# Where the head outputs are scaled out of PSUM in the first graph-attention layer: two rounds later or in the same round

## The chip, the cores and the metric

The kernel runs on one core of a Trainium2 chip. The metric is the device time of one execution in microseconds (us). The core's engines work side by side and wait for each other by semaphores: TensorE (PE, matmuls), VectorE (DVE), ScalarE (ACT), GpSimd (POOL), and SyncE (SP), which issues most of the DMA transfers. Each engine takes its own instructions in the order in which they are written.

## The reference, cut to what matters

The whole computation is a chain of four small graph networks over 256 nodes of 768 features, with a normalisation after each. The change lies in the third of them, in the first of its two attention layers, which has four heads of 192 features. For node n, heads h and the three relations r:

```python
xr = jnp.einsum('nd,rdf->rnf', x, W)
oi = xr[etype, dst]
oj = xr[etype, src]
qi = oi @ q
kj = oj @ k
alpha = jax.nn.leaky_relu(qi + kj, NEG_SLOPE)
m = jax.ops.segment_max(alpha, dst, num_segments=n_nodes)
e = jnp.exp(alpha - m[dst])
z = jax.ops.segment_sum(e, dst, num_segments=n_nodes)
a = e / (z[dst] + EPS)
msg = (a[:, :, None] * oj.reshape(-1, heads, out_ch)).reshape(-1, heads * out_ch)
out = jax.ops.segment_sum(msg, dst, num_segments=n_nodes)
return out + b
```

The kernel does this with dense matrices: for each head and each half of 128 destination nodes it forms 128 x 768 scores (three relations by 256 sources), takes exponentials, multiplies them with a matrix of edge counts, and multiplies the result with the rows `xr`.

## The kernel before, in words

The kernel is one program written engine by engine, with a hand-written order and a semaphore for every hand-over. The attention layer `l = 0` runs 2 x 4 = 8 units `u` (four heads times two halves of the nodes). A unit passes through these steps:

1. ACT `scores(u)` (L1184): three activations that add the query's part to the key's part, into `SC[u % 2]`.
2. DVE `row_max(u)` (L1608, L1610): the leaky slope, then a masked reduction over 768 columns that gives the row's extremum and signals `max_ready`.
3. ACT exponential (L1202) into `EX[u % 2]`, signals `exp_done`.
4. DVE multiplication with the edge counts and row sum (L1638; below called the product of u), signals `p_ready`; then the reciprocal of the sum (L1641).
5. PE `turn_probs(u)` (L822): six transposes of 128 x 128, after `p_ready`. ACT copies them out of PSUM (L1192).
6. PE `weighted_sum(u)` (L836): six matmuls of fp32 (the trace records each as two), 192 columns wide, into PSUM bank `u % 2`, signals `att_sum`.
7. DVE `head_out(u)` (L1618): reads that bank, multiplies by the reciprocal, adds the bias, writes the head's 192 columns of `hN`, signals `evicted`. `weighted_sum(u + 2)`, which writes the same bank, waits for it.

PE's loop is written as turn_probs(i), in the rounds i = 0 and i = 2 also the spreading of another head's keys (L812), and then weighted_sum(i - 1). So on PE the weighted sum of a unit comes only after the transposes of the unit that follows it. ACT's loop is scores(u + 1), exponential(u), copy of the turned unit u - 1. DVE's loop is row_max(u + 1), head_out(u - 2) from u = 2 on, product(u), reciprocal(u). After the loop DVE does head_out(6), the activation function `elu` of one half of the nodes, head_out(7) and the `elu` of the other; PE then transposes `hN`, and the second attention layer (`l = 1`, one head) begins with the long run of matmuls of L784. `keep_busy` (L416) issues PE matmuls whose results nobody reads.

The helper `then` (L1300) lets the next DVE instruction wait until the one it wraps is complete. Most of the trace's span, before and behind this layer, is other stages that the change doesn't touch.

Of the kernel before, what the change touches and what calls it, by code (L numbers as in the profile page):

```python
# [84 lines left out]
def build(nc, A):  # L85
    with ExitStack() as ctx:
# [1210 lines left out]
        def _(dve):  # L1297
            steps = [0]

            def then(ins):  # L1300
                steps[0] += 1
                ins.then_inc(dve_step, 1)
                dve.wait_ge(dve_step, steps[0])
# [128 lines left out]
            for g in range(2):  # L1432
# [15 lines left out]
                for c in range(STEPS):  # L1448
                    u, h, i = c // UB, c // QUADS % 2, c % QUADS
# [104 lines left out]
            def third_lo(w):  # L1554

                n, q = divmod(w, 3)
                dve.wait_ge(wt_hi, w + 1)
                V.tensor_tensor(WT[1][w % 2][:], W[n % 2][:, :, q * THIRD:(q + 1) * THIRD], WT[0][w % 2][:].bitcast(F32),  # L1558
                                ALU.subtract).then_inc(wt_ready, 1)
                if q == 2:  # L1560
                    dve.wait_ge(wt_ready, w + 1)
                    dve.sem_inc(w_used, 1)

            def rows_lo_turned(l):

                for i in range(3):
                    dve.wait_ge(ts_hi, 3 * l + i + 1)
                    V.tensor_tensor(TS[1][:, 2 * i:2 * i + 2, :], PS[:, 4 * l + i, :].rearrange("p (k n) -> p k n", k=2),  # L1568
                                    TS[0][:, 2 * i:2 * i + 2, :].bitcast(F32), ALU.subtract).then_inc(ts_ready, 1)
# [10 lines left out]
            for l, (H, bias) in enumerate(((HEADS1, 2), (1, 3))):  # L1580
                if l == 1:
                    rows_lo_turned(1)

                order = [2, 3, 4, 5, 6, "r0", 7, 8, "r1", 9, "r2", 10]
                for x in order:
                    if isinstance(x, int):
                        if 9 * l + x < 18:
                            third_lo(9 * l + x)
                        continue
                    r = int(x[1])  # L1590
                    for j in range(3 * r, 3 * r + 3):
                        if j == 7:
                            continue
                        k = 2 * j % KC
                        dve.wait_ge(xr_turned, l * 9 + j + 1)
                        V.tensor_copy(XT[:, r, k:k + 2, :], PS[:, 6 + j % 2, :].rearrange("p (k n) -> p k n", k=2)
                                      ).then_inc(xrT_copied, 1)
                    if r == 1 and l == 1:
                        then(V.tensor_tensor(xN[:], xN[:], biasN[:, bias, :].unsqueeze(1).to_broadcast([P, NT, FEAT]), ALU.add))
                dve.wait_ge(qk_done, l + 1)  # L1600
                V.tensor_scalar(qkN[:, :, :, 0:2 * H], PS[:, 3, 0:NT * R3 * 2 * H].rearrange("p (t r h) -> p t r h", t=NT, r=R3),
                                -1.0, None, ALU.mult).then_inc(qkn_copied, 1)

                def row_max(u):

                    c = u % 8
                    dve.wait_ge(score_done, u + 1)
                    then(V.scalar_tensor_tensor(out=SC[u % 2], in0=SC[u % 2], scalar=SLOPE, in1=SC[u % 2],  # L1608
                                                op0=ALU.mult, op1=ALU.min))
                    V.tensor_tensor_reduce(SC[u % 2], NM[:, (u - u0) % NT, :], SC[u % 2], 1.0, 3e38, ALU.add, ALU.min,  # L1610
                                           nmax[:, c:c + 1]).then_inc(max_ready, 1)

                def head_out(u):

                    h, t = divmod(u, NT)
                    cols = slice(h * (FEAT // H), (h + 1) * (FEAT // H))
                    dve.wait_ge(att_sum, u + 1)
                    V.scalar_tensor_tensor(out=hN[:, t, cols], in0=PS[:, u % 2, 0:FEAT // H], scalar=zinv[:, u:u + 1],  # L1618
                                           in1=biasN[:, bias, cols], op0=ALU.mult, op1=ALU.add).then_inc(evicted, 1)

                def elu(t):

                    flat = lambda a: a.rearrange("p a b -> p (a b)")
                    dve.wait_ge(evicted, 2 * H - 1 + t)
                    V.tensor_scalar(flat(MT[0][:, 3 * t:3 * t + 3, :]), hN[:, t, :], 0.0, None, ALU.min).then_inc(elu_min, 1)
                    then(V.tensor_scalar(hN[:, t, :], hN[:, t, :], 0.0, -1.0, ALU.max, ALU.add))
                    dve.wait_ge(elu_exp, t + 1)
                    V.tensor_tensor(hN[:, t, :], hN[:, t, :], flat(xT[:, 3 * t:3 * t + 3, :]), ALU.add).then_inc(att_done, 1)

                row_max(u0)  # L1630
                for u in range(u0, u0 + 2 * H):
                    if u + 1 < u0 + 2 * H:
                        row_max(u + 1)
                    if l == 0 and u >= 2:
                        head_out(u - 2)
                    dve.wait_ge(exp_done, u + 1)
                    c = u % 8
                    V.tensor_tensor_reduce(EX[u % 2], EX[u % 2], CN[:, (u - u0) % NT, :], 1.0, 1e-16, ALU.mult, ALU.add,  # L1638
                                           zsum[:, c:c + 1]).then_inc(p_ready, 1)
                    dve.wait_ge(p_ready, u + 1)  # L1640
                    then(V.reciprocal(zinv[:, c:c + 1], zsum[:, c:c + 1]))  # L1641
                if l == 0:
                    head_out(2 * H - 2)
                    elu(0)
                    head_out(2 * H - 1)
                    elu(1)
                else:
                    for t in range(NT):
                        for part in range(2):
                            dve.wait_ge(att_sum, u0 + 2 * t + part + 1)  # L1650
                            xv = xN[:, t, part * HALF:(part + 1) * HALF]
                            then(V.scalar_tensor_tensor(out=xv, in0=PS[:, 2 * t + part, 0:HALF], scalar=zinv[:, t:t + 1], in1=xv,
                                                        op0=ALU.mult, op1=ALU.add))
                            ins = V.bn_stats(stats[:, t, part, :], xv)
                    then(ins)
                u0 += 2 * H
# [163 lines left out]
```

## Time and profile before

| | us |
|---|---|
| median of 3 runs | 1174.87 |
| lowest and highest | 1174.24, 1179.64 |
| the profiled execution's own time | 1174.24 |
| its span in the profile | 1172.5 |
| PE busy in the span | 1108.9 (95%) |
| DVE busy | 742.5 (63%) |
| ACT busy | 553.8 (47%) |
| mean granted TensorE clock | 0.981 of full speed |

The span is what the trace shows from the first to the last instruction; the time of the run is 1.7 us longer. Busy shares are means over many stages with different limits, so they don't say what the one stage at 655 to 693 us is bound by.
### The profile page before, as it was taken

What the parts mean: (1) busy time and instruction counts of PE and PEld (TensorE: products, weight loads), DVE (VectorE), ACT (ScalarE), POOL (GpSimd) and SP (SyncE); (2) the same over time, 40 slices, a digit from 0 to 9 for tenths busy, and PEclk for the clock granted to TensorE, in tenths of its full rate; (3) what the DMA queues carried; (4) which work ended last, traced back from release to release, by engine and by line L of the source; (5) the groups of instructions that cost most, each with busy time, mean ns of one, the idle gap of its engine ahead of it and who ended that gap; (6) DMA issues with size and microseconds to landing.
All of it is one profiled execution on the core that took longest, in us unless ns stands there. A gap on an engine that the chain in (4) does not pass through costs nothing.

```text
span 1172.5 us, 17457 instructions
## 1 busy us (share of the span) xinstructions
PE 1108.9 (95%) x7386; PEld 915.0 (78%) x7386; DVE 742.5 (63%) x1056; ACT 553.8 (47%) x590; POOL 132.1 (11%) x84
## 2 busy tenths in 40 slices
PE   7999998999899999998999789999999999999987
PEld 5888886444699965447699779867999999999984
DVE  6953444888743158885354654245888888888862
ACT  0221015888433268882233534124666666666630
POOL 2100001555100025550000000000000000000000
PEclk9999999999999999999999999699999999999998
DMA  8143246211044371211324004404877777777730
GB/s 285 22 161 140 81 120 212 72 57 55 1 162 162 123 227 55 57 54 30 113 102 160 1 1 162 157 1 160 282 245 242 243 242 244 242 243 244 248 115 27
DMA packets 82210, 162.70 MB, mean 139 GB/s; under 512 B 4050, under 2 KB 60142, under 8 KB 81838
## 3 DMA queue, kind: packets, MB, share of 16 engines
q1 hardware_dynamic: 80736, 151.86, 38.8%
q0 software_dynamic: 1392, 9.66, 3.1%
q8 instruction: 61, 1.00, 0.3%
q14 instruction: 21, 0.17, 0.0%
HBM read 157.86 MB, written 0.80 MB: 135 GB/s over the span
## 4 chain that ended last, share of the span: by engine, by line
PE 75%; DVE 13%; ACT 6%; issue 4%; POOL 1%; DVEq 0%; ACTq 0%; POOLq 0%
PE PS L917 12%; PE PS L440 11%; PE PS L784 7%; PE PS L666 6%; PE PS L497 5%; PE PS L575 4%; PE PS L682 4%; PE PS L427 4%; DVE Wlo L1667 3%; PE PS L931 3%; PE PS L900 3%; PE PS L509 3%; ACT Whi L1225 3%; PE PS L836 2%; DVE PRD L1459 2%
## 5 line engine op out<-in xcount | busy, mean ns | idle before, releaser
L1667 DVE TENSOR_TENSOR Wlo<-W,Whi 128x2304 fp32r<-128x2304 f32 x68 | 173.7, 2556 | 43.3 <-ACT Whi L1225 43.2
L1225 ACT CAST Whi<-W 128x2304 fp32r<-128x2304 f32 x68 | 144.4, 2126 | 0.0
L917 PE MATMUL PS<-Whi,Mhi 128*128 128x384 f32 x408 | 139.6, 342 | 3.4 <-DVE Mlo L1696 3.4
L917 PE MATMUL PS<-Wlo,Mhi 128*128 128x384 f32 x408 | 136.6, 335 | 0.0
L917 PE MATMUL PS<-Whi,Mlo 128*128 128x384 f32 x408 | 136.5, 335 | 0.0
L401 POOL TENSOR_TENSOR PRDP<-arena 128x1024 f32<-128x1024 f32 x48 | 114.5, 2386 | 119.5 <-PE PS L682 89.0
L666 PE MATMUL PS<-QH,SEL 128*128 128x512 f32 x384 | 117.1, 427 | 10.1 <-DVE PRD L1459 3.9
L666 PEld LDWEIGHTS PS<-QH,SEL 128*128 128x128 f32 x384 | 65.6, 190 | 61.0 <-DVE PRD L1459 22.9
L1092 ACT ACTIVATE arena<-PS 128x1024 f32<-128x1024 f32 x96 | 98.4, 1025 | 28.1 <-PE PS L666 28.1
L1092 ACT ACTIVATE PS<-PS 128x1024 f32<-128x1024 f32 x96 | 98.1, 1022 | 0.0
L917 PEld LDWEIGHTS PS<-Whi,Mhi 128*128 128x128 f32 x408 | 76.7, 188 | 8.2 <-DVE Mlo L1696 8.2
L917 PEld LDWEIGHTS PS<-Whi,Mlo 128*128 128x128 f32 x408 | 76.8, 188 | 0.0
L917 PEld LDWEIGHTS PS<-Wlo,Mhi 128*128 128x128 f32 x408 | 76.6, 188 | 0.0
L1459 DVE TENSOR_TENSOR PRD<-PS,arena 128x1024 f32<-128x1024 f32 x48 | 58.5, 1218 | 13.9 <-ACT PS L1092 13.9
L1459 DVE TENSOR_TENSOR arena<-PS,arena 128x1024 f32<-128x1024 f32 x48 | 58.5, 1218 | 12.8 <-ACT PS L1092 12.8
L1237 ACT CAST Mhi<-PS 128x512 fp32r<-128x512 f32 x51 | 30.0, 589 | 76.8 <-PE PS L900 76.8
L784 PE MATMUL PS<-WThi,Thi 128*128 128x256 f32 x216 | 61.6, 285 | 0.6 <-DVE Tlo L1568 0.6
L784 PE MATMUL PS<-WTlo,Thi 128*128 128x256 f32 x216 | 61.1, 283 | 0.0
L784 PE MATMUL PS<-WThi,Tlo 128*128 128x256 f32 x216 | 61.1, 283 | 0.0
L1558 DVE TENSOR_TENSOR WTlo<-W,WThi 128x1536 fp32r<-128x1536 f32 x18 | 31.6, 1756 | 35.4 <-ACT WThi L1142 35.3
L900 PE MATMUL PS<-BB,Xhi 128*128 128x256 f32 x204 | 52.0, 289 | 0.5 <-DVE Mlo L1696 0.5
L900 PE MATMUL PS<-BB,Xlo 128*128 128x256 f32 x204 | 50.5, 281 | 0.0
(260 smaller groups left out, 2244.0 us busy)
## 6 DMA issues: line engine op xcount, KB each, us to landing
W<-in_L_rel SPq DMA_DIRECT2D x68, 1152.0 KB, 5.7
W<-in_W_rel SPq DMA_DIRECT2D x6, 2304.0 KB, 8.7
W<-in_W SPq DMA_DIRECT2D x6, 2304.0 KB, 8.5
arena<-in_qU SPq DMA_DIRECT2D x96, 128.0 KB, 2.6
W<-in_WqT SPq DMA_DIRECT2D x4, 2304.0 KB, 8.6
W<-in_W_root SPq DMA_DIRECT2D x2, 2304.0 KB, 13.3
W<-in_WgT SPq DMA_DIRECT2D x2, 2304.0 KB, 8.2
QH<-QH POOLq DMA_DIRECT2D x2, 1536.0 KB, 9.9
```

The lines of the kernel that those rows point to most:

```text
L401: nc.gpsimd.tensor_tensor(PRDP[k % 2], SIGP, QD[h], ALU.mult).then_inc(pool_prod, 1)
L427: mm = pe.matmul(PS[:, bank + 2 * t + h, 0:HALF], T[:, k, t * P:(t + 1) * P], Wm[:, k, h * HALF:(h + 1) * HALF], start=first and k == 0, s ...
L440: mm = pe.matmul(PS[:, bank + m // 2, (m % 2) * NODES:(m % 2 + 1) * NODES], Wm[:, k, m * P:(m + 1) * P], T[:, k, :], start=first and k == ...
L497: mm = pe.matmul(out, T[:, k, t * P:(t + 1) * P], Wm[:, k, q * THIRD:(q + 1) * THIRD], start=first and k == 0 and at % 2 == 0, stop=last a ...
L666: mm = pe.matmul(PS[:, 2 * (c % 3) + b // 2, :], SEL[:, i, :], QH[h][:, u, b:b + 2, :].rearrange("p b f -> p (b f)"), start=True, stop=True)
L784: mm = pe.matmul(PS[:, bank + at // 2, (at % 2) * THIRD:(at % 2 + 1) * THIRD], TS[a][:, k, t * P:(t + 1) * P], WT[b][w % 2][:, k, :], star ...
L900: mm = pe.matmul(PS[:, 6 + i % 2, kk * NODES:(kk + 1) * NODES], XS[part][:, t, k * P:(k + 1) * P], BB[:, t * NODES:(t + 1) * NODES], start ...
L917: mm = pe.matmul(PS[:, 4 + s % 2, 0:HALF], MS[a][mb][:, k, j * P:(j + 1) * P], WS[b][w % 3][:, k, :], start=n == 0, stop=n == 17)
L1092: nc.scalar.activation(out, sums, ACT.Sigmoid).then_inc(attn_done, 1)
L1225: nc.scalar.copy(WS[0][w % 3][:], W[(FIRST34 + r) % 2][:, :, q * HALF:(q + 1) * HALF]).then_inc(w_hi, 1)
L1459: V.tensor_tensor(PRD[k % 4], sig, QD[h], ALU.mult).then_inc(prod_done, 1)
L1667: V.tensor_tensor(WS[1][w % 3][:], W[(FIRST34 + r) % 2][:, :, q * HALF:(q + 1) * HALF], WS[0][w % 3][:].bitcast(F32), ALU.subtract).then_i ...
```

## The change

`head_out(u - 2)` stood ahead of the product of u. Now `head_out(u - 1)` stands behind the reciprocal of u. The loop's last turn so also does head_out(6), and the call behind the loop goes. No instruction is added or dropped, and only DVE's order differs; the second attention layer has no head_out and is the same.

```diff
                 for u in range(u0, u0 + 2 * H):
                     if u + 1 < u0 + 2 * H:
                         row_max(u + 1)
-                    if l == 0 and u >= 2:
-                        head_out(u - 2)
                     dve.wait_ge(exp_done, u + 1)
                     c = u % 8
                     V.tensor_tensor_reduce(EX[u % 2], EX[u % 2], CN[:, (u - u0) % NT, :], 1.0, 1e-16, ALU.mult, ALU.add,
                                            zsum[:, c:c + 1]).then_inc(p_ready, 1)
                     dve.wait_ge(p_ready, u + 1)
                     then(V.reciprocal(zinv[:, c:c + 1], zsum[:, c:c + 1]))
+                    if l == 0 and u:
+                        head_out(u - 1)
                 if l == 0:
-                    head_out(2 * H - 2)
                     elu(0)
                     head_out(2 * H - 1)
                     elu(1)
```

On DVE, in the middle of the loop, this stood in a row from one head_out to the next (L1608 and L1610 are row_max, L1618 is head_out, L1638 the product, L1641 the reciprocal):

```order
L1618 SCALAR_TENSOR_TENSOR hN<-PS,zinv,biasN 128x192 [waits att_sum]
L1638 ISA arena,zsum<-arena,selmem 128x768 [waits exp_done]
L1638 ISA zsum 128x1
L1641 RECIPROCAL zinv<-zsum 128x1 [waits p_ready]
L1608 SCALAR_TENSOR_TENSOR arena<-arena 128x768 [waits score_done,dve_step]
L1610 ISA arena,nmax<-selmem,arena 128x768 [waits dve_step]
L1610 ISA nmax 128x1
```

Now it is this, with the product at L1636 and the reciprocal at L1639:

```order
L1618 SCALAR_TENSOR_TENSOR hN<-PS,zinv,biasN 128x192 [waits att_sum,dve_step]
L1608 SCALAR_TENSOR_TENSOR arena<-arena 128x768 [waits score_done]
L1610 ISA arena,nmax<-selmem,arena 128x768 [waits dve_step]
L1610 ISA nmax 128x1
L1636 ISA arena,zsum<-arena,selmem 128x768 [waits exp_done]
L1636 ISA zsum 128x1
L1639 RECIPROCAL zinv<-zsum 128x1 [waits p_ready]
```

The head_out has moved from between row_max and the product to between the reciprocal and the next row_max, and it is the head_out of a unit one later.

At the loop's end, DVE's order was:

```order
L1618 SCALAR_TENSOR_TENSOR hN<-PS,zinv,biasN 128x192 [waits att_sum]
L1638 ISA arena,zsum<-arena,selmem 128x768 [waits exp_done]
L1638 ISA zsum 128x1
L1641 RECIPROCAL zinv<-zsum 128x1 [waits p_ready]
L1618 SCALAR_TENSOR_TENSOR hN<-PS,zinv,biasN 128x192 [waits att_sum,dve_step]
L1638 ISA arena,zsum<-arena,selmem 128x768 [waits exp_done]
L1638 ISA zsum 128x1
L1641 RECIPROCAL zinv<-zsum 128x1 [waits p_ready]
L1618 SCALAR_TENSOR_TENSOR hN<-PS,zinv,biasN 128x192 [waits att_sum,dve_step]
L1625 TENSOR_SCALAR MT_50<-hN 128x768 [waits evicted]
```

and is now:

```order
L1636 ISA arena,zsum<-arena,selmem 128x768 [waits exp_done]
L1636 ISA zsum 128x1
L1639 RECIPROCAL zinv<-zsum 128x1 [waits p_ready]
L1618 SCALAR_TENSOR_TENSOR hN<-PS,zinv,biasN 128x192 [waits att_sum,dve_step]
L1636 ISA arena,zsum<-arena,selmem 128x768 [waits exp_done]
L1636 ISA zsum 128x1
L1639 RECIPROCAL zinv<-zsum 128x1 [waits p_ready]
L1618 SCALAR_TENSOR_TENSOR hN<-PS,zinv,biasN 128x192 [waits att_sum,dve_step]
L1625 TENSOR_SCALAR MT_50<-hN 128x768 [waits evicted]
```

Behind the last row_max the two orders are the same: head_out(5), product(7), head_out(6), `elu`. On ACT, POOL and SP no row moves, and none on PE, where the same middle stretch reads so before and now (L822 are the transposes of a unit, L836 the weighted sum of the unit before it, L812 the spreading of a head's keys):

```order
L822 MATMUL PS<-ident,arena 128x128 x6
L836 MATMUL PS<-arena 128x192 x6
L822 MATMUL PS<-ident,arena 128x128 x6
L812 MATMUL PS<-ident,qkN 128x128 x6
L836 MATMUL PS<-arena 128x192 x6
L822 MATMUL PS<-ident,arena 128x128 x6
L836 MATMUL PS<-arena 128x192 x6
```

Every weighted sum still stands behind the transposes of the next unit.

## Rows read from the trace of the kernel before

**Rows 1.** The page: span, busy times, and shares of the chain.
```profile
span 1172.5 us, 17457 instructions
PE 1108.9 (95%) x7386; PEld 915.0 (78%) x7386; DVE 742.5 (63%) x1056; ACT 553.8 (47%) x590; POOL 132.1 (11%) x84
...
PE 75%; DVE 13%; ACT 6%; issue 4%; POOL 1%; DVEq 0%; ACTq 0%; POOLq 0%
```

**Rows 2.** Windows: the eight units, and the second layer behind them.
```profile
core 0: us, PE busy (x) PEld busy (x) DVE busy (x) ACT busy (x) POOL busy (x), PEclk, DMA share, GB/s
655.63:692.61 36.98, 25.29 (x168) 23.04 (x169) 25.15 (x55) 19.37 (x34) 0.00 (x0) 1.00 0.00 1
...
697.84:757.53 59.69, 57.95 (x432) 56.58 (x432) 20.43 (x19) 15.12 (x12) 0.60 (x1) 0.88 0.44 157
```

**Rows 3.** Chain, one round: start us, us, what (xcount).
```profile
668.40 0.42 DVE hN L1618
668.82 0.86 DVE arena L1638
...
669.74 0.88 PE PS L822 x6
670.62 1.97 PE PS L836 x12
...
672.61 0.42 DVE hN L1618
```

**Rows 4.** DVE timeline, same round: start, us, instruction, idle before and releaser.
```profile
668.73 0.95 DVE L1638 CUSTOM_DVE_ANT_0 arena<-arena,selmem 128x768 f32<-128x768 f32 x1
...
669.72 0.17 DVE L1641 RECIPROCAL zinv<-zsum 128x1 f32<-128x1 f32 x1
669.92 0.96 DVE L1608 SCALAR_TENSOR_TENSOR arena<-arena 128x768 f32<-128x768 f32 x1
670.91 0.96 DVE L1610 CUSTOM_DVE_ANT_0 arena<-selmem,arena 128x768 f32<-128x768 f32 x1
671.80 0.08 DVE L1610 DVE_READ_ACCUMULATOR2_ANT nmax<- 128x1 f32 x1
672.61 0.42 DVE L1618 SCALAR_TENSOR_TENSOR hN<-PS,zinv,biasN 128x192 f32<-128x192 f32 x1 [0.73 <-PE PS L836]
```

**Rows 5.** Waits, 654 to 692 us: total, times, longest.
```profile
DVE hN L1618 <- PE PS L836: 10.6, 7, 2.8
PE PS L822 <- DVE zsum L1638: 10.5, 8, 1.5
```

**Rows 6.** PE timeline: a wait between two rounds.
```profile
673.96 0.88 PE L822 MATMUL PS<-ident,arena 128*128 128x128 f32 x6 [1.39 <-DVE zsum L1638]
```

**Rows 7.** PE timeline: twelve transposes behind a short and behind a long gap.
```profile
788.64 1.53 PE L526 MATMUL PS<-ident,xN 128*128 128x128 f32 x12 [0.90 <-DVE xN L1531]
...
1139.72 2.82 PE L526 MATMUL PS<-ident,hN 128*128 128x128 f32 x12 [2.49 <-DVE hN L1772]
```

**Rows 8.** Windows around two falls of the granted clock, columns as in Rows 2.
```profile
195.00:197.00 2.00, 0.33 (x2) 0.00 (x0) 2.00 (x2) 2.00 (x3) 0.44 (x1) 1.00 1.03 418
197.00:199.00 2.00, 1.91 (x4) 1.15 (x4) 1.26 (x2) 0.98 (x2) 1.93 (x1) 0.53 1.03 415
199.00:201.00 2.00, 2.00 (x18) 0.82 (x18) 1.61 (x2) 1.27 (x2) 0.00 (x0) 0.61 0.13 48
...
1137.00:1139.00 2.00, 0.23 (x2) 0.00 (x0) 1.73 (x2) 0.00 (x0) 0.00 (x0) 1.00 0.03 8
1139.00:1141.00 2.00, 1.28 (x6) 1.28 (x7) 0.09 (x1) 0.00 (x0) 0.00 (x0) 0.55 0.03 8
1141.00:1143.00 2.00, 1.54 (x8) 1.14 (x6) 0.42 (x1) 0.42 (x1) 0.00 (x0) 0.59 0.00 0
```

**Rows 9.** Waits of PE, 696 to 756 us, behind the stage.
```profile
PE PS L768 <- DVE arena L1596: 0.8, 1, 0.8
PE PS L784 <- DVE Tlo L1568: 0.3, 1, 0.3
```

## The prediction

> **What bounds the kernel now.** I read the page first: PE is busy for 1108.9 us of a span of 1172.5 us and the chain of waits lies on it for 75% [rows 1]. That is a mean, and the change is in one stage, so the windows come next: over the eight units of the first attention layer, 655.63 to 692.61 us, PE is busy for only 25.29 of 36.98 us, DVE for 25.15 and ACT for 19.37, at full clock [rows 2]. No engine fills this stage; it must be a loop of engines that wait for each other. The waits say of which: head_out waited for the weighted sums seven times, 10.6 us in all, and PE's transposes for the product eight times, 10.5 us [rows 5]. The chain gives the loop in order [rows 3]: head_out 0.42, product 0.86, transposes of unit u 0.88, weighted sum of u - 1 1.97, next head_out. These are 4.13 us, and with some 0.08 us of hand-over they make the round from 668.40 to 672.61, 4.21 us. PE therefore idles for 1.39 us between its rounds [rows 6].
>
> The DVE timeline shows what is not in that loop [rows 4]. Behind the product DVE does the reciprocal and then row_max of the unit after next, whose two long instructions start at 669.92 and 670.91 and whose accumulator is read at 671.80: 1.88 us from start to end. All of it lies beside PE's 2.85 us of transposes and weighted sum, and DVE then still idles for 0.73 us before head_out can start. So row_max is free of cost now because it stands between the product, which releases PE, and the head_out, which waits for PE.
>
> **The change part by part.** No instruction is added or removed; the eight head_outs stay at 0.42 us. What counts is who stands behind a head_out that waits.
>
> The semaphores and PE's order decide when head_out(u - 1) may run. PE writes weighted sum(u - 1) behind the transposes of u, and these wait for the product of u. In the changed order head_out(u - 1) stands right behind product(u) and its reciprocal, so it is reached when PE has just begun those 2.85 us of work. DVE must sit idle for nearly all of them; behind it in DVE's row stand row_max(u + 2) and product(u + 1). Nothing of DVE is left that could run in that time except the 0.17 us reciprocal. The loop becomes: product, transposes, weighted sum, head_out, row_max, product. It is the old loop with row_max put in series.
>
> Price of one such round: the 1.88 us of row_max [rows 4]. I assume that behind head_out the next instruction starts as it did before, 0.33 us after it (668.40 to 668.73); were it held until the 0.42 us are over, a round would cost 0.1 us more, 0.5 us in all, which goes into the range. Number of rounds: row_max(0), (1) and (2) run ahead of the first head_out as before. Row_max(3) to row_max(7) now each stand behind a head_out, which makes five. Behind the last row_max the order is unchanged. Sum: 5 x 1.88 = 9.4 us.
>
> What else might gain or be late. The bank of PSUM is freed earlier in DVE's order, but the PE rows name no wait for a head_out, only for the product, so this gives nothing. ACT: the scores and exponential of a unit run one round ahead of their use. The exponential of u + 1 waits for row_max(u + 1), which now ends just ahead of product(u); ACT has the whole PE part of that round for its work, and product(u + 1) needs it a round later. ACT's copy of the turned unit stands behind that exponential, and the weighted sum that reads the copy is also a round away. I take both at 0; the bounds are 0 and, if a copy or an exponential of about 0.9 us were exposed in every round, 4.5 us, against which the 1.9 us longer round speaks. The spreading of a head's keys in round 2 lies on PE in both versions.
>
> Second part: TensorE's clock. PE's idle gap between rounds grows from 1.39 to 1.39 + 1.88 = 3.27 us, five times, with 2.85 us of work between. In this stage the trace has a granted clock of 1.00 throughout [rows 2], but with the short gaps. Behind the one later gap that is nearest in size, 2.49 us, twelve transposes took 2.82 us; behind a gap of 0.90 us the same twelve took 1.53 [rows 7]. The windows show why: PE was busy for 0.23 us of 1137 to 1139, and the next two windows stand at 0.55 and 0.59 of full speed, that is mostly at 1.2 GHz instead of 2.4. The same at 195 to 197 us, 0.33 us busy, then 0.53 and 0.61 [rows 8]. The five new gaps are all longer than either. So I expect that the clock falls in them.
>
> Cost of one fall: if PE has work throughout, 2 x (1 - 0.53) + 2 x (1 - 0.61) = 1.7 us, and from the other pair 2 x (0.45 + 0.41) = 1.7 as well. If part of the low stretch falls into idle time it costs less. If the clock doesn't come back before the next gap, the whole PE part of a round is done at half speed, which adds 2.85 us. The bounds are therefore 0 and 5 x 2.85 = 14.3 us. I take four falls at 1.7 us, 6.8 us, near one fall for each gap, since each gap is longer than the two after which the rows show one.
>
> The Trainium skill, "TensorE: Matmul & The Clock Gate", section "HAM oscillation — how this bites in real kernels", describes a loop of short bursts of matmuls with waits between them in which every burst starts at the low clock. By it the sum would be near the upper bound, 9.4 + 14.3 us. The trace agrees with its direction [rows 7, 8], though the stage before, with its gaps of 1.39 us, held full speed.
>
> Behind the stage nothing takes the shift back: from 697.84 to 757.53 us PE is busy for 57.95 of 59.69 us [rows 2], and its waits there are 0.8 and 0.3 us, on DVE and none on a transfer [rows 9]. That work starts later by as much as the stage ends later.
>
> Sum against the profiled execution: 1174.24 (span 1172.5 and 1.7 around it) + 9.4 + 6.8 = 1190.4. The median before is 0.6 us above that run, so I say 1191.
>
> **The rivals.**
> - The clock holds in spite of the gaps. For it: PE does work in every round, and the stage held 1.00 before. Against it: rows 7 and 8. Then the stage lengthens by 9.4 us alone: 1184.
> - The clock is low for all five rounds and doesn't recover between them. For it: 3.27 us idle against 2.85 us of work. Against it: at half speed PE's part of a round grows to 5.7 us of unbroken work, and at 199 to 201 the rows show the clock returning under unbroken work. 9.4 + 14.3 = 23.7: 1198.
> - Faster: the product is no longer queued behind a waiting head_out. In the old order product(u) starts only after a wait of 0.73 us and the 0.33 us of head_out. If head_out(u - 1) found its weighted sum ready, both would leave the loop, in six rounds: 6 x 1.06 = 6.4 us, 1168.5. It is decided by whether weighted sum(u - 1) is done when the reciprocal(u) is. PE's order puts it 2.85 us behind product(u), which speaks against it plainly.
> - The stage is longer, but the time isn't, because a transfer or another wait behind it was going to end last anyway: within 0.5% of 1175. Rows 9 speak against it; there is no such wait to take up 9 us.
>
> **How the numbers follow.** Clock falls in part: 0.67. Clock holds: 0.13. Low throughout: 0.15. Faster: 0.02. Shift absorbed: 0.03. The forecast is that of the likeliest, 1191. The range reaches from the case without a fall, 1184, to the case of all rounds low, 1198; with half of each edge case inside and the absorbed ones outside it holds some 8 in 10. Faster by over 0.5% (5.9 us, about what a measurement of this kernel can tell from no change) is 0.02, within it 0.03, slower 0.95, since even the case without any fall is 9.4 us or 0.8% longer.
>
> **What would show it.** In the profile of the changed kernel the wait of head_out on the weighted sum should come six or more times at about 2.6 us each, some 18 us in total instead of 10.6. The chain should have row_max, L1608 and L1610, in every round between head_out and the product. The start of one head_out to the next should be 6.1 us at full clock and up to 8.9 at the low one. PE's wait for the product should rise from 1.4 to 3.3 us in five rounds. The windows of the stage should have granted clocks below 1.00, and single transposes and sums twice as long there. The stage from the first product to the end of the last weighted sum should be 14 to 19 us longer, and the stages behind it as long as before. The prediction is wrong if the chain doesn't pass through row_max, if the clock stays at 1.00 (then 1184), or if the later matmul stages take back what this one loses.

## The result and the profile after

| | before | after |
|---|---|---|
| median (runs) | 1174.95 us (4) | 1196.78 us (4) |
| lowest and highest | 1174.24, 1179.64 | 1193.0, 1197.6 |
| profiled execution, its span | 1174.24, 1172.5 | 1195.51, 1193.8 |
| mean granted clock | 0.981 | 0.971 |

The changed kernel is slower: ratio 1.0157, 95% interval 1.0137 to 1.0179. The forecast was 1191 with a range of 1184 to 1198. In 17 further executions on record, the profiled one among them, the changed kernel took 1190.96 to 1196.82 us, all of them longer than any of the kernel before.

Two windows of each trace place the loss. The first runs from the first transposes of the eight units to the first transposes of `hN`; the second from the first matmul of L784 behind it to the end of the span. Of the kernel before (columns as in [rows 2]):

```profile
656.91:692.61 35.70, 25.29 (x168) 23.04 (x169) 23.91 (x51) 18.09 (x31) 0.00 (x0) 1.00 0.00 1
697.84:1172.50 474.66, 453.49 (x2818) 416.86 (x2818) 323.02 (x452) 238.09 (x236) 0.60 (x1) 0.97 0.58 191
```

The same two windows of the changed kernel:

```profile
656.92:713.16 56.24, 36.07 (x168) 33.40 (x169) 23.48 (x51) 18.56 (x31) 0.00 (x0) 0.76 0.00 0
718.39:1193.80 475.41, 453.62 (x2818) 416.46 (x2818) 323.08 (x452) 238.32 (x236) 0.61 (x1) 0.97 0.58 191
```

The stage grew from 35.70 to 56.24 us, by 20.54 of the 21.3 us of span. It starts at the same moment, and behind it the span differs by 0.75 us. The same 168 matmuls are busy for 36.07 instead of 25.29 us, and the clock of the stage is 0.76 instead of 1.00: beside the longer wait the matmuls themselves became slower, by 10.78 us in all.

The waits of the changed kernel, 654 to 713 us, answer to [rows 5]:

```profile
DVE hN L1618 <- PE PS L836: 31.7, 7, 6.8
ACT arena L1202 <- DVE nmax L1610: 21.4, 6, 5.8
PE PS L822 <- DVE zsum L1636: 20.2, 8, 3.3
```

The chain of waits through one round shows both parts (start, us, what; it answers to [rows 3]):

```profile
673.01 0.03 issue
673.04 0.02 DVEq L1617
673.06 0.06 issue
673.11 0.42 DVE hN L1618
673.53 0.88 DVE arena L1608
...
674.43 0.96 DVE arena L1610
...
675.40 0.87 DVE arena L1636
...
676.33 1.54 PE PS L822 x6
677.88 3.85 PE PS L836 x12
...
681.83 0.42 DVE hN L1618
```

Row_max, L1608 and L1610, now stands between head_out and the product. The six transposes take 1.54 us instead of 0.88 and the weighted sum 3.85 instead of 1.97. The head_out starts 0.10 us behind the end of the sum, where it was 0.03; it now waits for two semaphores instead of one, and the chain shows a sequencer step that was not there. The kernel before has the same step and 0.09 to 0.10 us ahead of its last two head_outs, which also wait for two.

PE's timeline has the five gaps, and behind them one that stayed short (in brackets the idle time and what ended it; [rows 6] had 1.39):

```profile
666.16 1.54 PE L822 MATMUL PS<-ident,arena 128*128 128x128 f32 x6 [3.34 <-DVE zsum L1636]
...
676.33 1.54 PE L822 MATMUL PS<-ident,arena 128*128 128x128 f32 x6 [3.33 <-DVE zsum L1636]
...
685.05 1.28 PE L822 MATMUL PS<-ident,arena 128*128 128x128 f32 x6 [3.33 <-DVE zsum L1636]
...
692.89 1.54 PE L822 MATMUL PS<-ident,arena 128*128 128x128 f32 x6 [3.33 <-DVE zsum L1636]
...
700.36 1.54 PE L822 MATMUL PS<-ident,arena 128*128 128x128 f32 x6 [3.33 <-DVE zsum L1636]
...
707.21 0.88 PE L822 MATMUL PS<-ident,arena 128*128 128x128 f32 x6 [1.46 <-DVE zsum L1636]
```

And the windows of the first of them show the clock going down while PE idles and coming back while it works (they answer to [rows 8]):

```profile
664.00:666.00 2.00, 0.00 (x0) 0.00 (x0) 1.97 (x4) 0.74 (x1) 0.00 (x0) 0.72 0.00 0
666.00:668.00 2.00, 1.84 (x9) 1.84 (x10) 0.27 (x3) 0.46 (x2) 0.00 (x0) 0.50 0.00 0
668.00:670.00 2.00, 2.00 (x11) 2.00 (x11) 0.00 (x0) 1.65 (x4) 0.00 (x0) 0.50 0.01 4
670.00:672.00 2.00, 2.00 (x9) 2.00 (x8) 0.00 (x0) 0.00 (x0) 0.00 (x0) 0.57 0.00 0
672.00:674.00 2.00, 1.00 (x7) 0.70 (x5) 0.89 (x2) 0.00 (x0) 0.00 (x0) 1.00 0.00 0
```

In the third of the five rounds the clock fell later. It stood at 1.00 to the end of the gap and fell some 0.3 us into the transposes, which began at 685.05; that is why they took 1.28 us and not 1.54:

```profile
684.80:685.00 0.20, 0.00 (x0) 0.00 (x0) 0.19 (x2) 0.20 (x1) 0.00 (x0) 1.00 0.00 0
685.20:685.40 0.20, 0.20 (x3) 0.20 (x3) 0.00 (x0) 0.00 (x0) 0.00 (x0) 0.94 0.00 0
685.40:685.60 0.20, 0.20 (x3) 0.20 (x2) 0.00 (x0) 0.00 (x0) 0.00 (x0) 0.50 0.00 0
```

So the 20.54 us can be taken apart. Serial row_max: five gaps, each 3.33 - 1.38 = 1.95 us longer, 9.75 us. Clock: the PE parts of the five rounds are, by the chain, 6.85, 5.39, 4.52, 4.15 and 5.39 us, against 4.19 in the first (it holds the spreading of keys) and 2.85 in the others, so 2.66 + 2.54 + 1.67 + 1.30 + 2.54 = 10.71 us. Together 20.46.

### The profile page after: what moved, and what is told of

It is laid out like the page before. It is cut to its first block, busy times and chain, and to the rows that moved or that the text cites. A ratio compares the mean times of both kernels' runs of the same rounds, so it can differ in the third digit from the quotient of the medians.

```text
span 1193.8 us, 17457 instructions
## 1 busy us (share of the span) xinstructions
PE 1120.0 (94%) x7386; PEld 926.1 (78%) x7386; DVE 742.0 (62%) x1056; ACT 554.5 (46%) x590; POOL 132.3 (11%) x84
## 4 chain that ended last, share of the span: by engine, by line
PE 74%; DVE 14%; ACT 6%; issue 4%; POOL 1%; DVEq 0%; ACTq 0%; POOLq 0%
PE PS L917 12%; PE PS L440 11%; PE PS L784 7%; PE PS L666 6%; PE PS L497 5%; PE PS L427 4%; PE PS L575 4%; PE PS L682 4%; DVE Wlo L1666 3%; PE PS L931 3%; PE PS L836 3%; PE PS L900 3%; PE PS L509 3%; ACT Whi L1225 3%; DVE PRD L1459 2%
## 5 line engine op out<-in xcount | busy, mean ns | idle before, releaser
L784 PE MATMUL PS<-WThi,Thi 128*128 128x256 f32 x216 | 61.6, 285 | 0.6 <-DVE Tlo L1568 0.6
L784 PE MATMUL PS<-WTlo,Thi 128*128 128x256 f32 x216 | 61.1, 283 | 0.0
L784 PE MATMUL PS<-WThi,Tlo 128*128 128x256 f32 x216 | 61.1, 283 | 0.0
```

Source lines behind the costliest of these rows:

```text
L784: mm = pe.matmul(PS[:, bank + at // 2, (at % 2) * THIRD:(at % 2 + 1) * THIRD], TS[a][:, k, t * P:(t + 1) * P], WT[b][w % 2][:, k, :], star ...
```

## The experiments

What a trace tells of the stage is sharper here than the whole time. The kernel before gave 1173.83 to 1182.48 us in 31 runs beside the first experiments, a spread larger than some of the effects. In the traces the part behind the stage takes 470.3 to 476.1 us with the same instructions; what differs there is how long the clock is low, and the same 2818 matmul records keep PE busy for 449.05 us in one trace and 454.52 in another. The part ahead of the stage varies too: the stage begins at 654.1 us in one trace and at 663.7 in another. So the verdicts rest on the stage's length, measured in each trace as in the windows above, and the ratio stands beside it. Each kernel has one trace (head_out(u - 2) behind the reciprocal has two), so the falls counted below are those of one execution.

| kernel | stage, us | against before | clock in the stage | PE gaps, us | span behind it | ratio, 95% interval |
|---|---|---|---|---|---|---|
| before | 35.70 | | 1.00 | 1.38 | 474.66 | |
| after | 56.24 | +20.54 | 0.76 | 3.33 | 475.41 | 1.0157, 1.0137 to 1.0179 |
| gaps filled, 20 matmuls | 45.46 | +9.76 | 1.00 | 1.15 | 471.98 | 1.0041, 1.0023 to 1.0059 |
| gaps filled, 9 matmuls | 51.92 | +16.22 | 0.87 | 2.35 | 470.26 | 1.0092, 1.0057 to 1.0127 |
| one round late | 40.20 | +4.50 | 0.92 | one of 3.33 | 471.01 | 1.0023, 0.9997 to 1.0049 |
| one dummy | 38.04 | +2.34 | 1.00 | 1.85 | 475.87 | 0.9993, 0.9968 to 1.0019 |
| two dummies | 46.94 | +11.24 | 0.85 | 2.32 | 470.74 | 1.0089, 1.0054 to 1.0124 |
| head_out(u - 2) behind | 28.91, 28.92 | -6.79 | 1.00 | 0 to 0.73 | 474.04, 476.06 | 0.9941, 0.9913 to 0.9969; 0.9939, 0.9915 to 0.9962 |
| head_out(u - 2) between | 28.86 | -6.84 | 1.00 | 0 to 0.85 | 475.25 | 0.9934, 0.991 to 0.9958 |

**The gaps filled.** The changed kernel, and on PE behind the weighted sums of rounds 1 to 5:

```diff
                     if i:
                         weighted_sum(u0 + i - 1)
+                    if l == 0 and 1 <= i <= 5:
+                        for _ in range(20):
+                            pe.matmul(PS[:, i % 2, 0:NODES], iotab[:, 0:P], iotab[:], start=True, stop=True)
```

> The changed kernel, with 20 further matmuls (bf16, 256 columns, results unread, into the PSUM bank that no one reads then) on PE behind the weighted sum of rounds 1 to 5, so in the five long gaps. They take about 20 x 0.115 = 2.3 us of each gap of 3.3 us, and DVE's path does not wait for them. Theory (row_max in series, 9.8 us, and beside it the clock, 10.7 us): the clock stays at 1.00 in the stage and the time is 1174.95 + 9.8 + 0.4 = about 1185. Rival (the changed order alone costs the 21 us, the low clock is only seen beside it): the time stays at 1195 to 1197.

Measured: median 1183.86 us of 12 runs, before 1177.98 beside it. PE's timeline of one round (L851 are the fillers):

```profile
673.47 0.87 PE L822 MATMUL PS<-ident,arena 128*128 128x128 f32 x6 [1.15 <-DVE zsum L1639]
674.18 2.12 PE L836 MATMUL PS<-arena 128*128 128x192 f32 x12
676.13 2.35 PE L851 MATMUL PS<-iotab 128*128 128x256 bf16 x20
679.63 0.87 PE L822 MATMUL PS<-ident,arena 128*128 128x128 f32 x6 [1.15 <-DVE zsum L1639]
```

DVE's order is that of the changed kernel, and the round is the 6.16 us that a serial row_max asks for; the transposes are back at 0.87 us. The stage, its window at full clock again, is 45.46 us:

```profile
656.73:702.19 45.46, 36.20 (x268) 32.69 (x268) 23.47 (x51) 18.53 (x31) 0.00 (x0) 1.00 0.00 1
```

The 100 unread matmuls took 10.78 us off the stage. That separates the two parts: 9.76 us are the serial row_max, 10.78 us the clock. The rival, that the order alone costs it all, falls. The time's ratio says less than the stage, 0.41% or 4.8 us (the medians lie 5.9 us apart); in the one trace the span behind the stage is 2.7 us shorter than before's. Whether a stage that ends 10 us later regularly shifts the low stretches behind it to a cheaper place, I can't say from one trace for each kernel.

**Half of the filling.** The same with `range(9)`.

> The changed kernel with 9 unread matmuls instead of 20 behind the weighted sum of rounds 1 to 5, about 1.0 us of each 3.3 us gap, so that PE is idle for 2.3 us of it. If the clock depends on how much of a round PE works, and not on the wait's length as such, this lies between: fewer falls than the five of the changed kernel, the stage 9.8 us longer than before plus 0 to 8 us. If any filling at all is enough, 9.8 us alone as with 20. If it needs the gap to be nearly full, the whole 20.5 us.

Measured: 1188.39 us, 4 runs. The gaps are 2.35 us (one 2.19) and the transposes take 1.54, 0.88, 1.32, 0.88 and 1.54 us. In the second of these rounds the clock fell only behind the transposes, and the weighted sum took 3.63 us instead of 2.12. So four of the five rounds met the low clock, three of them in their transposes. The stage is 16.22 us longer than before, so the clock costs 6.46 us of it instead of 10.78. It lies between, in the 0 to 8 us that the first expectation gave. The condition that it names isn't shown: with gaps of nearly the same length and no fillers (two dummies, below) the clock cost 6.5 us as well.

**One round late.** The kernel before with

```diff
-                    if l == 0 and u >= 2:
+                    if l == 0 and u >= 2 and u != 4:
                         head_out(u - 2)
...
                     then(V.reciprocal(zinv[:, c:c + 1], zsum[:, c:c + 1]))
+                    if l == 0 and u == 3:
+                        head_out(u - 1)
```

> The kernel before, with only one head_out, that of unit 2, moved up behind the reciprocal of unit 3, so that one row_max (unit 5) stands behind a waiting head_out. Theory: one serial row_max of 1.95 us, and behind its single gap of 3.3 us a fall of the clock of at most 1.7 to 2.6 us: 1178.5 to 1179.5. Rival (the clock falls only through the repetition of gaps): 1.95 us alone, 1176.9, with the clock at 1.00 in the stage.

Measured: 1178.82 us, 12 runs, not told apart from before by the time. PE's timeline of the stage does tell it:

```profile
669.69 0.87 PE L822 MATMUL PS<-ident,arena 128*128 128x128 f32 x6 [1.38 <-DVE zsum L1638]
670.40 2.12 PE L836 MATMUL PS<-arena 128*128 128x192 f32 x12
675.86 1.54 PE L822 MATMUL PS<-ident,arena 128*128 128x128 f32 x6 [3.33 <-DVE zsum L1638]
677.19 4.05 PE L836 MATMUL PS<-arena 128*128 128x192 f32 x12
682.62 0.88 PE L822 MATMUL PS<-ident,arena 128*128 128x128 f32 x6 [1.39 <-DVE zsum L1638]
```

A single gap of 3.33 us was enough in this trace, and the round behind it ran wholly at the low clock. The stage is 4.50 us longer: 1.95 for row_max and 2.55 for the clock. The rival, a fall only by repetition, is out, since one such fall contradicts it. The size is at the upper end of what I expected.

**A gap without the change.** The kernel before with an unread DVE instruction between head_out and product in five rounds:

```diff
                         head_out(u - 2)
+                    if l == 0 and 2 <= u <= 6:
+                        V.tensor_scalar(MT[1][:, 0:3, :].rearrange("p a b -> p (a b)")[:, 0:768], CN[:, 0, 0:768], 0.0, None, ALU.min)
                     dve.wait_ge(exp_done, u + 1)
```

> The kernel before, with one DVE instruction more (128 x 768, about 0.55 us, result unread) between head_out and product in five rounds, so PE's gaps grow from 1.39 to about 1.87 us and nothing else changes. If the clock falls only for gaps above 2 us: 5 x 0.48 = 2.4 us, 1177.4, clock 1.00 in the stage. If gaps of 1.9 us already let it fall: 2 to 10 us more, 1179 to 1187.

Measured: 1177.29 us, 12 runs. Gaps of 1.85 us, five times; the stage +2.34 us, which is 5 x 0.47; its clock 1.00. No fall. The ratio of the times, 0.9993, is too coarse for 2.3 us. With a second such instruction (into `MT[1][:, 3:6, :]`):

> The kernel before with two unread DVE instructions (128 x 768 each) between head_out and product in five rounds, so PE's gaps grow from 1.39 to about 2.35 us. In series: 5 x 0.96 = 4.8 us. The clock: with 1.85 us gaps no fall in the stage was seen, with 3.33 us one in every gap. If the length of the gap decides, some of the gaps bring falls here: the stage 5 to 10 us longer than before; without any, 4.8 us.

Measured: 1185.33 us, 6 runs. Gaps of 2.32 us; the transposes behind them take 1.54, 0.88, 1.32, 1.32 and 1.32 us. Four of five rounds met the low clock: in the first it fell in the gap, in the three with 1.32 us it fell about 0.3 us into the transposes. Two of these rounds:

```profile
670.32 0.88 PE L822 MATMUL PS<-ident,arena 128*128 128x128 f32 x6 [2.32 <-DVE zsum L1641]
671.03 2.12 PE L836 MATMUL PS<-arena 128*128 128x192 f32 x12
675.47 1.32 PE L822 MATMUL PS<-ident,arena 128*128 128x128 f32 x6 [2.32 <-DVE zsum L1641]
676.58 3.39 PE L836 MATMUL PS<-arena 128*128 128x192 f32 x12
```

The stage is 11.24 us longer, of which 5 x 0.94 = 4.7 are the longer gaps and 6.5 the clock:

```profile
654.09:701.03 46.94, 31.85 (x168) 29.60 (x168) 28.60 (x61) 18.10 (x31) 0.00 (x0) 0.85 0.00 1
```

This has neither the moved head_out nor a serial row_max; a longer idle time of PE alone brings the falls. The length of the gap before a burst is not the whole of it, though. In the trace of the kernel before, at one of the two falls of [rows 8], the gap was only 1.76 us, less than the 1.85 us that brought none in five rounds of the run with one dummy. PE had done 0.73 us of work between that gap and one of 1.14 us:

```profile
194.60 0.73 PE L666 MATMUL PS<-QH,SEL 128*128 128x512 f32 x2 [1.14 <-ACT arena L1092]
197.09 2.06 PE L666 MATMUL PS<-QH,SEL 128*128 128x512 f32 x4 [1.76 <-DVE arena L1459]
```

**The head_out of two rounds back, behind the reciprocal.** Only the place of the change, not its unit:

```diff
-                    if l == 0 and u >= 2:
-                        head_out(u - 2)
                     dve.wait_ge(exp_done, u + 1)
...
                     then(V.reciprocal(zinv[:, c:c + 1], zsum[:, c:c + 1]))
+                    if l == 0 and u >= 2:
+                        head_out(u - 2)
```

> The head_out of unit u - 2, as before, but behind the product and reciprocal of u instead of ahead of the product. Theory (what costs is that head_out is asked for before its weighted sum can exist): here the sum is complete when DVE gets there, head_out leaves the loop, the loop is bound by DVE's own work of some 0.88 + 0.2 + 0.34 + 1.88 + 0.1 = 3.4 us for a round instead of 4.21, and six rounds gain 0.8 us each: about 1170. Rival (any head_out behind the product is late for the bank of PSUM that the weighted sum of u needs, so PE waits for it): no gain or slower, 1175 to 1180.

Measured: 1171.62 us of 8 runs, ratio 0.9941. The chain of two rounds:

```profile
670.35 0.17 DVE zinv L1639
...
670.54 0.42 DVE hN L1618
670.96 0.87 DVE arena L1608
...
671.86 0.96 DVE arena L1610
...
672.83 0.87 DVE arena L1636
...
673.74 0.17 DVE zinv L1639
...
673.94 0.42 DVE hN L1618
```

In these rounds the chain stays on DVE, 3.40 us from head_out to head_out instead of 4.21: head_out no longer waits, since the sum that it reads was finished while DVE did row_max and the product. Its waits in the stage fall from 10.6 to 4.1 us:

```profile
DVE hN L1618 <- PE PS L836: 4.1, 3, 2.1
```

The stage is 6.79 us shorter. I had expected six rounds at 0.8 us, 4.9 us; the stage gives more, and the ratio, 0.59% or 6.9 us, agrees with the stage. From one unit's transposes to the next, the six rounds are 1.14, 1.54, 0.72, 0.82, 0.82 and 1.62 us shorter: three as expected, and three by more, where PE's wait for the product shrank from some 1.4 us to 0.24 or vanished. The same kernel once more:

> The kernel with the head_out of u - 2 behind the reciprocal of u once more, on the chip of the others: again 6.8 us less in the stage (28.9 instead of 35.7 us from the first transposes to those of hN), and a time some 5 to 7 us below the kernel before.

Measured: 1170.11 us of 9 runs beside 1176.24 before, stage 28.92 us. It holds.

**The head_out between product and reciprocal.** The call ahead of the product is gone here too.

```diff
                                            zsum[:, c:c + 1]).then_inc(p_ready, 1)
+                    if l == 0 and u >= 2:
+                        head_out(u - 2)
                     dve.wait_ge(p_ready, u + 1)
```

> As the kernel with the head_out of u - 2 behind the reciprocal of u, but with that head_out between the product and the reciprocal, where DVE waits for the product's end in any case. Theory: the round is bound by DVE's own work, so this saves the 0.1 us of that wait in up to six rounds: the stage 0.3 to 0.7 us shorter than there. Rival (the round is bound by PE or ACT): the same stage.

Measured: 1168.06 us of 6 runs, ratio 0.9934. The interval overlaps that of the one before, and the stage, 28.86 us, is the same within 0.1. Where DVE sets the round it is shorter (672.39 to 675.66, 3.27 us), but the head_out that is reached sooner waited 0.99 us for its sum in another round, where it had been 0.75. The expected gain of 0.3 to 0.7 us isn't there.

**The part behind the stage.** The version with head_out(u - 2) behind the reciprocal, and in the second attention layer:

```diff
                                        start=k == 0, stop=k == KC - 1)
+                    if l == 1 and not (r == R3 - 1 and t == NT - 1):
+                        for _ in range(3):
+                            pe.matmul(PS[:, 3, NODES:2 * NODES], iotab[:, 0:P], iotab[:], start=True, stop=True)
                 return mm
```

> The kernel with the head_out of u - 2 behind the reciprocal of u, and in the second attention layer 15 unread matmuls of 256 columns set between the groups of 2-column matmuls of L768. What the clock does outside the changed stage: every trace so far has its longest stretch at 1.2 GHz there (743 to 764 us before), of another length in each, and the span behind the stage, 470.3 to 476.1 us, goes with it. Theory: with wide matmuls between, the clock stays up for more of that stretch; the fillers cost 15 x 0.11 = 1.6 us, the low stretch gives back up to some 5 us: the span behind the stage 468 to 472 us, the time 2 to 5 us below the 1170 to 1172 without them, and a narrower spread. Rival (the low clock there comes from something else): 1.6 us slower, the same spread.

Measured: 1169.98 us of 12 runs, ratio 0.9943 (0.9923 to 0.9963), 1166.55 to 1175.93. The trace has the low clock again, from 739 to 756 us, and the span behind the stage is 1168.2 - 690.65 = 477.55 us, longer than in any other trace; without the 1.6 us that I expected of the fillers it would lie among them. The window in which the clock fell, and the narrow matmuls at the low clock:

```profile
738.00:740.00 2.00, 2.00 (x17) 1.91 (x15) 0.00 (x0) 0.00 (x0) 0.00 (x0) 0.75 0.86 296
...
744.07 2.72 PE L768 MATMUL PS<-qk,arena 128*128 128x2 f32 x12 [0.78 <-DVE arena L1599]
```

The theory missed: these fillers don't hold the clock up, and neither the time nor the spread gained. The rival's 1.6 us is too small to be told from none. PE was busy for all of the window in which the clock fell, here and in the kernel before (1.00 us of 743 to 744, clock 0.63), each time at the two-column matmuls of L768. So this fall doesn't come behind an idle gap, and what would prevent it is open.

## Why the prediction was right, and where it was off

- **The loop and what closes it: right.** No engine fills the stage. Behind the moved head_out DVE idles for PE's whole part, and row_max is in series. The chain of the changed kernel goes through it in the five rounds named and not behind the last row_max, where the gap is 1.46 us as before.
- **Five times 1.88, 9.4 us: measured 9.75** in the changed kernel and 9.76 with the gaps filled. The missing 0.07 us of a round is the later start of head_out behind the sum, 0.10 instead of 0.03. I had looked for such a 0.1 us on the other side of head_out; the next instruction does start 0.34 us behind it, as I had assumed.
- **ACT at nothing: right.** Its exponential now waits for row_max, 21.4 us in all, but no row of PE names ACT as what it waited for, and with the clock up the stage is just the serial sum.
- **PE's gap of 3.27 us: measured 3.33.**
- **The clock falls in the gaps: right in kind, too small.** The step that failed is the term "four falls at 1.7 us, 6.8 us". All five gaps brought one (four within the gap, one just behind it), and they cost 10.71 us, 1.30 to 2.66 each. Five falls at 1.7 us would have been 8.5; the other 2.2 us are the size of a fall. The 1.7 was the cost of one fall and return read from [rows 8]. A round behind a 3.3 us gap is low for all or most of its transposes and, in two of five rounds, for all of its weighted sum, so the price went up to the 2.54 us that such a PE part loses, not the full 2.85 of the bound. One such gap alone already cost 2.55 us. The measured 10.71 us lies about midway between the 6.8 of the sum and the bound of 14.3, and the stage's growth, for which I had named 14 to 19 us, was 20.5.
- **By the Trainium skill**, "TensorE: Matmul & The Clock Gate", section "HAM oscillation — how this bites in real kernels", each burst behind a wait starts at the low clock. The trace agrees in four rounds of five (1.54 us for transposes that take 0.88); in the third the burst started at full clock and lost it some 0.3 us later (1.28 us). The 23.7 us that the prediction set beside it is the prediction's own upper bound, with all of each burst low. The bursts in the third and fourth of the rounds came back to full clock early, hence 20.5.
- **The wait of head_out: 31.7 us, not some 18.** Most of it is the same error: its length is that of PE's part, which the low clock lengthened. With the gaps filled and the clock up it was 21.0 us; the 3 us that are left are the keys' spreading in one round and waits of 2.8 us where I had put 2.6. A round took 7.5 to 8.7 us, the one with the spreading of keys 10.2, above the 8.9 that I gave as the upper end, because I had left that work out there.
- **Nothing behind it gives the shift back: right for the changed kernel**, 474.66 and 475.41 us. But the traces of the experiments go from 470.3 to 476.1 us there with the same instructions, so a few us of the whole time are decided elsewhere. The forecast of 1191 was 5.8 us low: 3.9 us by the clock term, 0.35 by the start of head_out; the rest is within that spread.
- **The faster rival** named the right prize in the wrong place. Taking head_out out of the loop is worth 6.8 us, against 6.4 estimated (the nearness is luck: I had 1.06 us in each of six rounds, and they gave 0.72 to 1.62), but only for the head_out of two rounds back, whose sum is done when DVE gets there.

## What to carry to other kernels

Before an instruction that waits is moved, ask on which work of the other engine its wait depends, and what stands behind it on its own engine: moved behind the signal that starts the other engine's round, but for a result of that same round, it turns all the work behind it from hidden into serial. Ask for the result of a round earlier and the same place is a gain: here 6.8 us off a stage of 35.7, against 20.5 us on it. And a wait that leaves TensorE idle has a second price: work out what the matmuls behind it cost at half the clock, for all of them as the upper bound and not for one typical fall alone, and check it with unread matmuls in the gap.

## What the runs showed of the hardware that I had not expected

- Twenty unread bf16 matmuls of 256 columns, 2.35 us long, in each of five gaps of 3.33 us took 10.78 us off the stage.
- With PE's part of a round unchanged, gaps of 1.85 us brought no fall in five, gaps of 2.32 us four in five, gaps of 3.33 us five in five, in one trace each. Elsewhere the clock fell behind a gap of 1.76 us, and at the two-column matmuls of L768 it fell while PE was busy throughout.
- The fall does not always come within the gap: in one of five rounds with 3.33 us, and in three of five with 2.32 us, the burst began at full clock and lost it about 0.3 us later.
- A head_out that waits for two semaphores started 0.10 us behind the weighted sum, where with one it was 0.03. Where it was the reciprocal that came last (head_out(u - 2) behind it), it started 0.02 to 0.03 us behind that.
- The same instructions behind the stage took between 470.3 and 476.1 us, by low-clock stretches that begin at about the same points of the kernel but have a length of their own in each trace. Whole times of this kernel therefore tell less of a change of a few us than the stage in a trace does.
